# Eight small matmuls with zeros behind each tap-weight sum on TensorE

**Profiler page.** One profiled execution on the slowest core, in us unless ns is written; L12 is line 12 of the kernel. 1 busy time (PEld: TensorE's weight loads), 2 busy tenths in 40 slices (PEclk: granted clock), 3 DMA queues, 4 the chain that ended last, 5 costly groups with the idle time before them and its releaser, 6 DMA issues.

```text
span 718.3 us, 7610 instructions; the slowest of 8 cores (705.8 to 718.3 us)
## 1 busy us (share of the span) xinstructions
PE 477.7 (66%) x3018; PEld 266.3 (37%) x3018; DVE 439.1 (61%) x587; ACT 223.1 (31%) x315; POOL 93.8 (13%) x62
## 2 busy tenths in 40 slices
PE   0999799986049849894666692336786766458156
PEld 0484334332012334741254341113563534246145
DVE  4004248999501531345999999998669969963001
ACT  1523320000502561229562547216412432112000
POOL 5001115335200000010001120022010001001200
PEclk9989899999568969797656796557889997569658
DMA  8999100000293068500711121707587573868781
GB/s 271 361 350 349 59 1 0 0 1 0 55 231 78 1 185 190 131 33 0 256 41 44 44 67 44 252 22 187 148 214 216 159 181 89 245 169 204 180 225 63
DMA packets 92133, 95.99 MB, mean 134 GB/s; under 512 B 59456, under 2 KB 70720, under 8 KB 91456
## 3 DMA queue, kind: packets, MB, share of 16 engines
q1 hardware_dynamic: 91712, 94.93, 46.3%
q0 software_dynamic: 384, 0.56, 0.4%
HBM read 37.41 MB, written 45.09 MB: 115 GB/s over the span
## 4 chain that ended last, share of the span: by engine, by line
PE 32%; DVE 24%; SPq 17%; DMA 11%; issue 8%; ACT 7%; POOL 1%; POOLq 0%; DVEq 0%; ACTq 0%
SPq L501 9%; PE ps L612 9%; DMA near_samp<-img_dram 5%; DVE partial L1344 4%; DVE hats_spread L1355 4%; PE ps L839 4%; SPq L517 4%; PE ps L681 3%; PE ps L756 3%; SPq L505 3%; DMA taps_dram<-partial 3%; DVE hats_spread L1344 2%; PE ps L853 2%; DVE work L1035 2%; PE ps L637 2%
## 5 line engine op out<-in xcount | busy, mean ns | idle before, releaser
L813 PE MATMUL ps<-hats_spread,cst 128*128 128x448 f32 x72 | 48.7, 767 | 84.0 <-DVE hats_spread L1355 81.7
L1355 DVE TENSOR_TENSOR hats_spread<-hats_spread,partial 128x1344 f32<-128x1344 f32 x48 | 74.6, 1553 | 0.1
L681 PE MATMUL ps<-work,early_weights 128*128 128x512 f32 x144 | 65.4, 601 | 9.2 <-DVE near_samp L1035 3.2
L1638 ACT ACTIVATE partial<-hats_spread 128x128 f32<-128x128 f32 x36 | 15.7, 435 | 159.7 <-PE ps L815 119.7
L839 PE MATMUL ps<-band,near_samp 128*16 128x96 f32 (+1 forms) x1344 | 31.5, 263 | 42.0 <-DMA near_samp<-img_dram 36.4
L813 PEld LDWEIGHTS ps<-hats_spread,cst 128*128 128x128 f32 x72 | 14.9, 245 | 100.9 <-DVE hats_spread L1355 95.1
L839 PEld LDWEIGHTS ps<-band,near_samp 128*16 128x16 f32 x1344 | 29.5, 113 | 48.4 <-issue 48.4
L681 PEld LDWEIGHTS ps<-work,early_weights 128*128 128x128 f32 x144 | 26.2, 189 | 48.3 <-issue 26.0
L814 PE MATMUL ps<-hats_spread,cst 128*128 128x384 f32 x72 | 40.1, 648 | 0.0
L853 PE MATMUL ps<-near_samp,wout 128*128 128x256 f32 x128 | 35.5, 426 | 6.0 <-ACT near_samp L1651 5.7
L1344 DVE TENSOR_TENSOR partial<-hats_spread 128x1344 f32<-128x1344 f32 x24 | 39.1, 1631 | 0.0
(11 more groups left out here) (318 smaller groups left out, 911.7 us busy)
## 6 DMA issues: line engine op xcount, KB each, us to landing
band<-taps_dram SPq DMA_DIRECT2D x56, 288.0 KB
taps_dram<-partial SPq DMA_DIRECT2D x36, 384.0 KB
taps_dram<-hats_spread SPq DMA_DIRECT2D x10, 1280.0 KB, 18.4
near_samp<-img_dram SPq DMA_DIRECT2D x42, 128.0 KB
work<-xp_qx SPq DMA_DIRECT2D x8, 396.0 KB, 6.8
work<-band SPq DMA_DIRECT2D x8, 396.0 KB, 6.4
img_dram<-hats_spread SPq DMA_DIRECT2D x2, 1344.0 KB, 23.8
band<-taps_dram SPq DMA_DIRECT2D x28, 96.0 KB
```

Source lines behind the costliest of these rows:

```text
L681: pe.matmul(m.bank(4 + i % 4), w2x[:, half, tap, :], m.tr[:, h * HALF:(h + 1) * HALF], start=True, stop=True).then_inc(s_w[f], 1)
L813: pe.matmul(bank(4 + at % 2, inner), ident, parts[:, 1, :], start=True, stop=False)
L1355: done = build(vec.tensor_tensor(total, total, spare, ALU.add))
```

**Old kernel.**

| what | value |
|---|---|
| time, median of 3 | 717.56 us (716.34 to 720.22) |
| the profiled execution | 720.19 us, span 718.3 us |
| spans of the eight cores | 705.8 to 718.3 us |
| mean granted TensorE clock of the cores | 0.814 to 0.832 |
| TensorE matmul busy | 477.7 us (66%) |
| VectorE busy | 439.1 us (61%) |
| ScalarE busy | 223.1 us (31%) |
| sums (lines 813 to 815), busy | 48.7 + 40.1 + 38.9 us, in 36 units from 344 to 652 us |
| chain that ended last | TensorE 32%, VectorE 24%, issue of DMAs on SyncE 17%, DMA 11%, issue 8%, ScalarE 7% |

**Computes.**

```python
x = x + _L0_conv_ref(_gn(x), ...)
x = x + _L1_conv_ref(_gn(x), ...)
x = x + _L2_conv_ref(_gn(x), ...)
x = x + _L3_conv_ref(_gn(x), ...)
# in _L3_conv_ref:
xproj = inp @ in_w + in_b
offset = x1 @ off_w + off_b
mask = softmax((x1 @ mask_w + mask_b).reshape(N, H, W, G, P), -1)
out = _dcnv3_core(xproj, offset, mask)     # bilinear samples, weighted by mask, summed over 9 taps
out = out @ out_w + out_b
```

**Change tried.** After the three matmuls of a unit's sum, TensorE waits until ScalarE has emptied the other of the two PSUM banks (that of the unit before), and then runs eight matmuls of a 128x128 tile of zeros with 64 columns of constants into a region of that bank. The next unit's sum starts with `start=True` and overwrites it. Nothing else reads the result. `HG` is 64, `inner` is 448.

```diff
@@ -64,6 +64,7 @@
 RING = 2
+IDLE_FILL = 8
 POINTS = TAPS * TG
@@ -813,6 +814,9 @@
                     pe.matmul(bank(4 + at % 2, inner), ident, parts[:, 1, :], start=True, stop=False)
                     pe.matmul(bank(4 + at % 2, inner - HG), ident, parts[:, 0, HG:E * HG], start=False, stop=False)
                     pe.matmul(bank(4 + at % 2, inner - HG, HG), ident, parts[:, 2, 0:inner - HG], start=False, stop=True).then_inc(s_sum, 1)
+                    wait(pe, s_wrow, at)
+                    for _ in range(IDLE_FILL):
+                        pe.matmul(bank(5 - at % 2, HG, inner), zeros[:, :], cst[:, 0:HG], start=True, stop=True)
```

**Effect.** The edit cost 4.7% of the run time.

The kernel with the change takes 752.91 us (752.59 to 753.4, 4 runs) against 718.89 us (716.34 to 721.39) for the kernel before in the same comparison. The ratio is 1.0474, with a 95% interval of 1.0432 to 1.0516: it is slower by 34 us, on every core (spans 739.8 to 750.9 us in the profiled execution).

The account below looks back on a forecast made before the run. VectorE was taken to bound 345 to 480 us, and a chain of DMA and sampling waits from 500 us on. Costs 4.5 + 4 + 6 = 14.5, less 3 and about 5, gave plus 6.5: 724 us, range 714 to 736.

Parts of the forecast that it names:

- The price of a block: In all 36 units: 16 added records at 0.13 to 0.15 us each, 2.2 us per unit, 79 us in all.
- Extra matmuls cost little there: From 345 to 480 us, where most sums run: VectorE bounds, busy 19.79 of 20 us, so added matmuls cost little.
- The new wait: Sampling held behind ScalarE's copy: 4.5 us at 533.21, 4 near 583.69, and 6 for some four further sums.
- What comes back: Taken off the cost: 3 us absorbed by DMA waits, about 5 us from sums and sampling at a higher clock.
- Not slower: Fillers hold the clock near full through sampling, saving over 15 us against 14.5: 712 us; faster 0.17, same 0.20.

**Why the prediction had the direction right and the size wrong.**

The change was forecast to cost 6.5 us, with a range of 714 to 736 us, and it cost 34, to 752.91 us.

The main cause is TensorE's order. The fillers and the wait in front of them stand in the queue ahead of matmuls that set the end, above all at seven of the 36 units (numbered 0 to 35, 18 per image). With wait and fillers behind units 17 and 35 alone the kernel lost 19.7 us, behind units 5 to 9 alone 9.0 us, and behind the other 29 units together 6.5 us (9.4 by the lowest times). These sum to 35.2, against the 34 of the change. The time that TensorE spends on fillers is not the cause as such: 61.6 us of them behind those 29 units cost 6.5 to 9.4 us. The net forecast of 6.5 us is about what these 29 units cost; what it missed is the other seven, 9.0 and 19.7 us.

Point by point:

- **The price of a block.** It was put at 2.2 us per unit at full clock and 79 us in all, from records of 2 and of 256 columns. The sum measured 79.3 us, but that is luck: at full clock a block took 1.9 us (0.11 us per record, as with 2 columns, and not 0.13 to 0.15), and blocks at the slow clock took up to 3.7 us, which the forecast did not price. Two errors met in the mean, and the blocks of 3.35 to 3.68 us behind a wait were among those on the chain.
- **"Extra matmuls cost little there", from 345 to 480 us.** This step failed. It was read from a stretch of 20 us in which VectorE was busy 19.8. Between 393 and 435 us of the same stage, the chain runs through TensorE: a sum, then matmuls of the second image's last layers, then a sum. From 420 to 440 us TensorE was busy 20.00 of 20 us, where it had been busy 11.48 before. Five blocks of 1.7 to 2.4 us stood on the chain there, and running those five alone cost 9.0 us. VectorE's busy share over a window does not say which engine the chain passes through within the stage: from 400 to 440 us of the kernel before it was 38.7 of 40 us, too.
- **The new wait.** That it can block the sampling was foreseen, but this step too failed, as the two places priced were the lesser ones. The prediction took those where the sampling met a held ScalarE at 533 us and 583 us, for 4.5 and 4 us. At the first the lag of the kernel after grew by 4.6 us, as priced; at the second by 5.4 us, but by 657 us the lag was 2.1 us below that behind the first. The costly places are the last units of the two images, 17 and 35. There the next work of TensorE, points far off and sampling for the first image and the output matmuls for the second, stands right behind the filler. At unit 17 the copy it waits for hangs on a store that SyncE issues only after 12 band loads and 6 image loads. TensorE waited 9.0 us before the fillers of unit 17 and 4.9 us before those of unit 35, where it had not waited for ScalarE. With the wait and no matmul at all the kernel lost 12.6 us. For unit 17 this could be read before: ScalarE's copy of unit 16 started at 507.24 and its sum was done long before, so a wait for it behind unit 17's sum had to last until 508.5, later than the sampling's start at 506.09. Behind the wait come the fillers, 3.7 us, and the matmuls for the points far off, 3.8 us at the slow clock, which in the kernel before had run while TensorE waited for a load.
- **What comes back.** 3 us were taken off for waits on loads and 5 us for a higher clock. No run measured either by itself. The granted clock between 440 and 500 us rose from 0.64 to 0.71 (1.0 is 2.4 GHz), and the mean record of 448 columns in the sums fell from 767 to 724 ns. The sums in that stage are off the chain, and the clock fell again between them: of the five that stood behind a wait for VectorE, the four with a wait of 4.35 to 10.96 us began at the slow price, 1.48 to 1.49 us for a pair of 384 columns, although fillers had run ahead of the wait, and the one with a wait of 1.09 us ran at 0.81. The Trainium skill, on the page "TensorE: Matmul & The Clock Gate", section "Why this matters for your kernels", says that idle gaps between bursts of matmuls bring the clock down to half. The trace agrees as far as it goes: before the sum at 353.87 us lay a gap of 3.60 us, and this sum ran at the slow price.
- **"Not slower", at 712 us, if the fillers hold the clock.** Its sum does not give 712: 15 us saved against 14.5, from 717.56, is 717, or 714 with the 3 us for loads. And no run bears it out. Even with all fillers moved ahead of the sums, where no wait is added, cores 0 to 3 lost 10.5 us at a granted clock of 0.853 to 0.859 in the profiled execution, while the cores of the kernel before had 0.814 to 0.832 in theirs.

That the wait and the fillers delay unrelated work at all follows from the queue. The Trainium skill, in the section "Part 3: Packing small matmuls — row/col tiling" of the same page, has matmuls start and end strictly in program order. The trace agrees: at unit 17 TensorE stood for 9.01 us while its next matmul, line 781, whose counterpart ran at 497.67 us before, waited behind the filler.

What stays open: the 6.5 to 9.4 us of the other 29 units were not divided further. The chain of the full change shows three more blocks (2.00, 3.35 and 1.73 us) at units between 18 and 34, which come to 7.1 us, but no run took them alone. Neither was the wait divided from the fillers at single units. Fillers behind the sum without the wait for ScalarE were not tried: TensorE would write to a bank that ScalarE may be reading. On the page "PSUM — Partial Sum Buffer", section "PSUM bank collisions raise a hardware error", the Trainium skill calls that a collision even where the columns differ; no run here shows it.

**What to carry to other kernels.**

Filler work is free only where nothing on the chain stands behind it in the same queue. Walk the engine's program order and ask for each copy of it what comes next and when that was ready; do not multiply a price by an idle share. A wait that adds no new dependence between tiles still costs if it moves ahead of other work: look up when its releaser fires in the trace before, at every place, and above all at the last turn of a loop, where the next stage begins. A filler meant to hold the clock has to buy more on the chain than it puts there. Here blocks ahead of waits of 4.35 to 10.96 us left the sums behind the waits at the slow price, and one right in front of a sum (3.65 us, at a granted clock of 0.50) left the sum behind it there as well; no run had fillers that end right in front of every sum.

**What the runs showed of the hardware.**

A block of sixteen records with 64 columns took 1.73 us on the chain at a granted clock of 1.00 (three blocks between 418 and 436 us) and 3.67 to 3.68 us at the slow one after a wait, 0.11 and 0.23 us per record. The load of the same 128x128 zeros is repeated for each record (576 loads of 219 ns in the mean), and 64 columns cost no more than the 2 columns of line 772, 0.11 us per record.

TensorE's granted clock can stay at the lower level while the engine hardly pauses. With the fillers ahead of the sum, one core was busy 10.57 of 10.60 us from 365.4 to 376.0 us, with records of one column, the fillers and the start of a sum, and the granted clock was 0.50 throughout: the block took 3.65 us.
